# Attention's constants asked for by the loader, its first statistics ahead of the weights' low parts, and zeros sent in the rounds

## The chip, the cores and the metric

The kernel runs on one core of one Trainium2 chip. The metric is the device time of one execution in microseconds (us), lower is better. The core has five engines that run side by side: PE (TensorE, matrix products), DVE (VectorE), ACT (ScalarE), POOL (GpSimd) and SP (SyncE, used here only to ask for transfers). ACT and SP each have a hardware queue for transfers (DMA) between the chip's memory and the on-chip memory. Engines wait for each other, and for transfers, through semaphores.

## The reference

Tokens are 4096 rows of 256 numbers. Three parts follow one another, each with a residual:

```python
x = x + 0.5 * ffn(layernorm(x))          # 16 experts, each takes its best-scored rows, and a shared one
x = x + attn_and_moe(layernorm(x))
x = x + 0.5 * ffn(layernorm(x))
```
The middle part is linear attention over two sequences of 2048 tokens in chunks of 64, then a mixture of 8 experts:
```python
x = rmsnorm(x, norm1) ; q = phi(rope(x@Wq+bq)) ; k = phi(rope(x@Wk+bk)) ; v = x@Wv+bv ; g = sigmoid(x@Wg+bg)
S += k^T v ; Z += sum(k) ; out = g * (q@S) / (q@Z)      # chunk after chunk
x = x + out@Wo + bo
x = x + moe(rmsnorm(x, norm2))           # router_W picks 2 of 8 experts for each token
```

## The kernel before, in words

The program runs its stages one after the other, with a barrier of all engines between them: feed-forward 1 (fronts `f1s`, experts `f1e`), attention (`ma`), the mixture's experts (`me`), feed-forward 2. The change touches attention alone.

Attention works on 32 tiles of 128 tokens. Tile r goes through some twenty steps on four engines. Each engine has its own list of pairs (lag, step), and `rounds` runs over n = 0, 1, 2, ...: in round n it does each step of the list, in the order in which the list has them, for the tile r = n - lag. So an engine's order is fixed by the list; whether it waits is decided by semaphores. The steps that matter here are the first ones:

- `stat(r)` on DVE (lag 0, L1801): mean and variance of a tile, once its load has landed; its last instruction also waits until `norm(r-2)` is done.
- `root(r)` on POOL (lag 1, L1520): three small instructions (`ma_mv`, `ma_rs`, `ma_shift`) that make scale and shift of the normalisation.
- `norm(r)` on ACT (lag 1, L1705): two passes over the tile; the second writes `ma_a`.
- `turn_a(r)` on PE (lag 2, L1597): transposes `ma_a` with the identity `ma_ident` into `ma_ps_ah`.
- `split_at(r)` on ACT and `split_low(r)` on DVE (lag 2, L1714 and L1812): the high and the low part of the transposed tile, `ma_at_hi` and `ma_at_lo`.
- `project_qk(r)` on PE (lag 3, L1612): the first large product, begun with a product of the bias rows (L1606). For r = 0 it also waits for `pick_done`, `bias_done` and `w_lo_done`, that is for the bias's low part and the weights' low parts.

What comes ahead of the rounds:

- ACT asks, on its own queue, for the norm scale, the two halves of the projection weights (`ma_w_raw`, 512 KB each), the bias broadcast to 128 rows (512 KB), then nine constants (L1694: identity 64 KB, rope 256 KB, bo 128 KB, mask 68 KB, wo 256 KB, norm2, router, cst 444.5 KB, router bias), and sends 1280 KB of zeros to the spare rows behind the attention's output (L1696). Only then does it make the high parts of the weights (`ma_w_hi`, L1701) and of the bias (`ma_bias_rows`, L1703).
- SP asks for the 4 MB of `ma_x_all` in ten transfers (L1500), in the order of LOADS: tiles 0 of both sequences (128 KB each), tiles 1 to 3 (384 KB each), then 512 KB each. It first waits until the last rows of the stage before have landed.
- DVE fills `zeros` and some others, makes the weights' low parts (`weights_low`, two instructions of 128x1024, L1888), and starts its rounds. After the first round it makes the bias's low part (`bias_low`, L1882).
- PE, POOL and DVE wait for all nine constants by one semaphore: `const_in` at 16 * 9 (L1577 ahead of all PE's rounds, L1533, L1875).

Of the kernel before, what the change touches and what calls it, by code (L numbers as in the profile page):

```python
# [15 lines left out]
P = 128  # L16
# [1389 lines left out]
def attention(nc, tag, x_in, acc, w, consts, norm2, cst, rb, logits, h_rows, spare, last):  # L1406
# [15 lines left out]
    with Scope(nc, tag) as s:  # L1422
# [30 lines left out]
        ps_num, ps_o = s.ps("ps_num", (P, 2, HW)), s.ps("ps_o", (P, 2, D))  # L1453
        const_in, w_hi_done, w_lo_done, set_up = (s.sem(n) for n in ("const_in", "w_hi_done", "w_lo_done", "set_up"))
        w_in, scale_in, bias_in = [s.sem(f"w_in{k}") for k in range(K)], s.sem("scale_in"), s.sem("bias_in")
        rows_rounded, bias_done, pick_done = s.sem("rows_rounded"), s.sem("bias_done"), s.sem("pick_done")
# [16 lines left out]
        block = s.enter_context(nc.Block(no_gpsimd_drain=True))  # L1473
        N_CONST = 9

        def tile(r):
            return r // 2 + r % 2 * Q
# [7 lines left out]

        def rounds(steps, after_first=None):

            for n in range(T + max(lag for lag, _ in steps)):
                if n == 1 and after_first:
                    after_first()  # L1490
                for lag, step in steps:
                    if 0 <= n - lag < T:
                        step(n - lag)

        @block.sync
        def _(sp):
            last.wait(sp)
            for i, (q0, q1) in enumerate(LOADS):
                for u in range(2):
                    sp.dma_start(x_all[:, u * Q + q0:u * Q + q1], rows_of(x_in, u * Q + q0, q1 - q0)  # L1500
                                 ).then_inc(x_in_s[i][u], 16)
            def store_total(r):
                sp.wait_ge(total_done, r + 1)
                sp.dma_start(rows_of(acc, tile(r)), x_all[:, tile(r):tile(r) + 1]).then_inc(stored, 16)

            def store_h(r):
                sp.wait_ge(h_done, r + 1)
                sp.dma_start(rows_of(h_rows, tile(r)), h[:, r % H_RING:r % H_RING + 1]).then_inc(h_out[r % H_RING], 16)

            rounds([(7, store_total), (9, store_h)])  # L1510
            sp.wait_ge(stored, 16 * T)
            for u in range(H_RING):
                sp.wait_ge(h_out[u], 16 * (T // H_RING))
# [169 lines left out]
        def _(act):  # L1683
# [3 lines left out]
            act.dma_start(bias[:], w["qkvg_b"].to_broadcast([P, 4 * D])).then_inc(bias_in, 16)  # L1687
            for dst, src in ((ident[:], consts[:, C_IDENT:C_IDENT + P]),
                             (rope[:].rearrange("p q c j -> p q (c j)"), w["rope"]),
                             (bo[:], w["bo"].to_broadcast([P, D])),  # L1690
                             (mask[:], consts[:, C_MASK:C_MASK + HW]), (wo[:], w["wo"]),
                             (norm2[:], w["norm2"]), (router_raw[:], w["router"]), (cst[:], consts),
                             (rb[:], w["router_b"].to_broadcast([P, MOE_E]))):
                act.dma_start(dst, src).then_inc(const_in, 16)  # L1694
            act.wait_ge(set_up, 1)
            act.dma_start(spare.rearrange("(t p) d -> p t d", p=P),  # L1696
                          zeros[:, 0:D].unsqueeze(1).to_broadcast([P, MOE_CAP // P, D])).then_inc(spare_out, 16)
            act.wait_ge(scale_in, 16)
            for k in range(K):
                act.wait_ge(w_in[k], 16)  # L1700
                act.activation(w_hi[:, k], w_raw[:, k], ACT.Copy, scale=scale[:, k:k + 1]).then_inc(w_hi_done, 1)  # L1701
            act.wait_ge(bias_in, 16)
            act.copy(bias_rows[:], bias[:]).then_inc(rows_rounded, 1)  # L1703

# [76 lines left out]
            def keep_score(r):  # L1781
                act.wait_ge(score_done, r + 1)
                act.wait_ge(q_turned, min(r + 7, T))
                act.copy(logits[:, tile(r), :], ps_score).then_inc(score_kept, 1)

            rounds([(4, values), (11, keep_score), (5, copy_qt), (4, exp_rot), (3, copy_qk), (6, copy_ot), (10, copy_ht),
                    (2, split_at), (1, norm), (7, sum_squares), (9, normalise_h)])
            act.wait_ge(spare_out, 16)

        @block.vector  # L1790
        def _(dve):
# [20 lines left out]
            def split_low(r):  # L1812
                dve.wait_ge(at_hi_done, r + 1)
                dve.tensor_tensor(at_lo[:, r % 2], ps_a, as_f32(at_hi[:, r % 2]), ALU.subtract).then_inc(at_done, 1)

            def rotate(r):
                u = r % 2
                if r == 0:
                    scale_router()
                dve.wait_ge(qk_copied, r + 1)  # L1820
# [53 lines left out]
            def scale_router():  # L1874
                dve.wait_ge(const_in, 16 * N_CONST)  # L1875
                for k in range(K):
# [8 lines left out]
            def weights_low():  # L1885
                for k in range(K):
# [3 lines left out]

            weights_low()
            rounds([(6, divide), (5, state0), (0, stat), (4, feature), (3, rotate), (5, state1), (2, split_low),
                    (6, add_out)], after_first=bias_low)

# [106 lines left out]
```

## Time and profile before

| | |
|---|---|
| time, median of 3 runs | 2399.43 us (2396.47 to 2401.53) |
| the profiled execution | 2399.88 us, span 2398.1 us |
| PE busy | 2250.6 us, 94% of the span |
| DVE, ACT, POOL busy | 69%, 38%, 36% |
| attention | about 783 to 1066 us of the span |

The span is the time from the first to the last instruction on the core; the profiled execution's own time is 1.8 us longer. Times in the rows are microseconds from the span's start unless marked ns; L12 is line 12 of the kernel before. A row of the timeline has its start, how long it took, the engine (ACTq and SPq are the queues' issuing instructions), the line, the operation with what it writes and reads, and in brackets how long the engine had been idle and who released it.

### The profile page before, as it was taken

Reading aid. Unit: us, or ns where it says so; the run is one execution under the profiler, and the core shown is the slowest. Engines: PE = TensorE matmul, PEld = TensorE weight load, DVE = VectorE, ACT = ScalarE, POOL = GpSimd, SP = SyncE. Lnnn points to the kernel's source line nnn. Section 1 sums busy time; section 2 is a strip of 40 time slices with the busy share of each in tenths; the row PEclk is TensorE's granted clock in tenths of the full one; section 3 lists DMA queues with packets and bytes.
Section 4 is the critical chain, followed back from the end, with each engine's and each line's share of the span. In section 5 each row is a group of like instructions: output and inputs, shape, how many; then the busy total and the mean of one; then the engine's idle time right before and its main releaser. Section 6 shows DMA issues by size and latency. Waiting matters only on the chain. (4 is left out here: it accounts for less than half of the span.)

```text
span 2398.1 us, 37926 instructions
## 1 busy us (share of the span) xinstructions
PE 2250.6 (94%) x13564; PEld 1951.5 (81%) x13564; DVE 1652.5 (69%) x3584; ACT 908.1 (38%) x1704; POOL 872.7 (36%) x920
## 2 busy tenths in 40 slices
PE   6998999999999699976999999977998999999998
PEld 5887888888888477754889999976887888888887
DVE  5775777777776566656766666645775777777775
ACT  5222333333333566641323333425222333333332
POOL 4201233323332677731514444434201323333332
PEclk9998999999999799986989999998998999999999
DMA  5003354444543411012414444444013444544452
GB/s 179 27 27 120 110 134 130 116 133 127 132 112 73 148 34 36 32 57 65 88 40 84 85 85 83 83 61 153 27 36 119 118 131 128 133 112 141 124 134 45
DMA packets 154107, 228.04 MB, mean 95 GB/s; under 512 B 33344, under 2 KB 104512, under 8 KB 153920
## 3 DMA queue, kind: packets, MB, share of 16 engines
q1 hardware_dynamic: 102368, 157.16, 20.9%
q0 software_dynamic: 39936, 55.93, 13.5%
q10 hardware_dynamic: 11616, 12.53, 1.6%
q8 instruction: 109, 1.79, 0.3%
q14 instruction: 78, 0.64, 0.1%
HBM read 171.16 MB, written 54.39 MB: 94 GB/s over the span
## 5 line engine op out<-in xcount | busy, mean ns | idle before, releaser
L1184 ACT ACTIVATE me_act_f<-me_in,me_bias 128x512 f32<-128x512 f32 (+1 forms) x192 | 119.3, 621 | 296.4 <-PE me_in L142 293.0
L1184 ACT ACTIVATE f2e_silu<-f2e_in,f2e_bias 128x512 f32<-128x512 f32 (+1 forms) x136 | 90.3, 664 | 340.2 <-PE f2e_in L142 292.6
L1184 ACT ACTIVATE f1e_silu<-f1e_in,f1e_bias 128x512 f32<-128x512 f32 (+1 forms) x136 | 90.3, 664 | 339.8 <-PE f1e_in L142 291.7
L140 PE MATMUL f1e_in<-f1e_xt_hi,f1e_w_hi 128*128 128x512 f32 (+1 forms) x544 | 208.6, 383 | 3.8 <-DVE f1e_xt_lo L1252 2.3
L140 PE MATMUL f2e_in<-f2e_xt_hi,f2e_w_hi 128*128 128x512 f32 (+1 forms) x544 | 208.3, 383 | 4.1 <-DVE f2e_xt_lo L1252 2.3
L142 PE MATMUL f1e_in<-f1e_xt_hi,f1e_w_lo 128*128 128x512 f32 (+1 forms) x544 | 207.8, 382 | 0.0
L142 PE MATMUL f2e_in<-f2e_xt_hi,f2e_w_lo 128*128 128x512 f32 (+1 forms) x544 | 207.7, 382 | 0.0
L141 PE MATMUL f1e_in<-f1e_xt_lo,f1e_w_hi 128*128 128x512 f32 (+1 forms) x544 | 207.4, 381 | 0.0
L141 PE MATMUL f2e_in<-f2e_xt_lo,f2e_w_hi 128*128 128x512 f32 (+1 forms) x544 | 207.1, 381 | 0.0
L140 PE MATMUL me_down<-me_w_hi,me_act_hi 128*128 128x256 f32 x640 | 183.7, 287 | 0.0
L141 PE MATMUL me_down<-me_w_lo,me_act_hi 128*128 128x256 f32 x640 | 179.8, 281 | 0.0
L142 PE MATMUL me_down<-me_w_hi,me_act_lo 128*128 128x256 f32 x640 | 179.5, 281 | 0.0
L1290 DVE SCALAR_TENSOR_TENSOR f1e_act_f<-f1e_in,f1e_bias,f1e_silu 128x512 f32<-128x512 f32 (+1 forms) x136 | 97.7, 718 | 107.8 <-ACT f1e_silu L1184 82.2
L1290 DVE SCALAR_TENSOR_TENSOR f2e_act_f<-f2e_in,f2e_bias,f2e_silu 128x512 f32<-128x512 f32 (+1 forms) x136 | 97.7, 719 | 107.1 <-ACT f2e_silu L1184 82.1
L1293 DVE CAST me_act_hi<-me_act_f 128x512 fp32r<-128x512 f32 (+1 forms) x192 | 74.5, 388 | 126.9 <-ACT me_act_f L1184 120.6
L1039 POOL DMA_INDIRECT after_moe<-me_out,me_sid x78 | 128.6, 1648 | 84.5 <-DVE me_out L1306 63.0
L1039 POOL DMA_INDIRECT after_ffn<-f1e_out,f1e_sid x62 | 99.5, 1604 | 146.1 <-DVE f1e_out L1306 132.1
L1039 POOL DMA_INDIRECT out<-f2e_out,f2e_sid x62 | 99.4, 1604 | 146.0 <-DVE f2e_out L1306 132.0
L140 PE MATMUL f1e_down<-f1e_w_hi,f1e_act_hi 128*128 128x256 f32 x512 | 147.3, 288 | 0.8 <-DVE f1e_act_lo L1294 0.5
L140 PE MATMUL f2e_down<-f2e_w_hi,f2e_act_hi 128*128 128x256 f32 x512 | 147.3, 288 | 0.8 <-DVE f2e_act_lo L1294 0.5
L140 PE MATMUL me_in<-me_xt_hi,me_w_hi 128*128 128x512 f32 (+1 forms) x384 | 138.5, 361 | 9.6 <-DVE me_act_lo L1294 7.7
L142 PE MATMUL f2e_down<-f2e_w_hi,f2e_act_lo 128*128 128x256 f32 x512 | 144.2, 282 | 0.0
(453 smaller groups left out, 6981.7 us busy)
## 6 DMA issues: line engine op xcount, KB each, us to landing
f_raw<-in_ffn_w SPq DMA_DIRECT2D x256, 384.0 KB, 3.8
m_raw<-in_moe_w SPq DMA_DIRECT2D x64, 256.0 KB, 2.9
f1s_x_all<-in_x SPq DMA_DIRECT2D x8, 512.0 KB, 8.1
after_ffn<-f1s_out SPq DMA_DIRECT2D x8, 512.0 KB, 2.9
after_moe<-ma_x_all SPq DMA_DIRECT2D x32, 128.0 KB, 1.7
m_h<-ma_h SPq DMA_DIRECT2D x32, 128.0 KB, 1.7
f2s_x_all<-after_moe SPq DMA_DIRECT2D x8, 512.0 KB, 8.3
out<-f2s_out SPq DMA_DIRECT2D x8, 512.0 KB, 2.9
```

What stands on the lines that cost most here:

```text
L140: pe.matmul(out, lh, rh, start=first, stop=False, skip_group_check=True)
L141: pe.matmul(out, lh, rl, start=False, stop=False, skip_group_check=True)
L142: return pe.matmul(out, ll, rh, start=False, stop=last, skip_group_check=True)
L1039: pool.indirect_dma_start(out=acc, out_offset=bass.IndirectOffsetOnAxis(ap=sid[:, j:j + 1], axis=0), in_=out_tile(e, b, j), in_offset=None ...
L1184: act.activation(dst[:, st % 2, 0:n], ps_in[st % 2][0][:, 0:n], func, bias=bias[:, b, f:f + 1]).then_inc(silu_done, 1)
L1290: own.step(dve.scalar_tensor_tensor(act_n, ps_in[st % 2][1][:, 0:n], bias[:, b, F_T + f:F_T + f + 1], silu[:, st % 2, 0:n], ALU.add, ALU.m ...
L1293: own.step(dve.tensor_copy(hi_n, act_n))
```

## The change

Five edits, all in `attention`:

1. The nine constants are asked for by SP and not by ACT. Five of them (identity, rope, bo, mask, wo) stand between the first and the second pair of loads and count on `const_in`; the other four (norm2, router, cst, router bias) stand behind all loads and count on a new semaphore `late_in`, for which only `scale_router` waits.
2. The zeros are sent by ACT inside its rounds, behind `keep_score(0)`, in round 11.
3. ACT's copy of the bias (`round_bias`) moves from ahead of the rounds to the start of round 2, behind `norm(0)`.
4. DVE's `weights_low` moves from ahead of the rounds to behind round 0, so behind `stat(0)`; `bias_low` moves from behind round 0 to behind `split_low(0)`, in round 2.
5. DVE's `scale_router` moves from `rotate(0)` (round 3) to `rotate(4)` (round 7).

```diff
-        N_CONST = 9
+        N_CONST, N_LATE = 5, 4
...
         @block.sync
         def _(sp):
             last.wait(sp)
-            for i, (q0, q1) in enumerate(LOADS):
+
+            def load(i):
+                q0, q1 = LOADS[i]
                 for u in range(2):
                     sp.dma_start(x_all[:, u * Q + q0:u * Q + q1], rows_of(x_in, u * Q + q0, q1 - q0)
                                  ).then_inc(x_in_s[i][u], 16)
+
+            load(0)
+            for dst, src in ((ident[:], consts[:, C_IDENT:C_IDENT + P]),
+                             (rope[:].rearrange("p q c j -> p q (c j)"), w["rope"]),
+                             (bo[:], w["bo"].to_broadcast([P, D])),
+                             (mask[:], consts[:, C_MASK:C_MASK + HW]), (wo[:], w["wo"])):
+                sp.dma_start(dst, src).then_inc(const_in, 16)
+            for i in range(1, len(LOADS)):
+                load(i)
+            for dst, src in ((norm2[:], w["norm2"]), (router_raw[:], w["router"]), (cst[:], consts),
+                             (rb[:], w["router_b"].to_broadcast([P, MOE_E]))):
+                sp.dma_start(dst, src).then_inc(late_in, 16)
...
@@ ACT, ahead of its rounds @@
-            for dst, src in ((ident[:], consts[:, C_IDENT:C_IDENT + P]),
-                             (rope[:].rearrange("p q c j -> p q (c j)"), w["rope"]),
-                             (bo[:], w["bo"].to_broadcast([P, D])),
-                             (mask[:], consts[:, C_MASK:C_MASK + HW]), (wo[:], w["wo"]),
-                             (norm2[:], w["norm2"]), (router_raw[:], w["router"]), (cst[:], consts),
-                             (rb[:], w["router_b"].to_broadcast([P, MOE_E]))):
-                act.dma_start(dst, src).then_inc(const_in, 16)
-            act.wait_ge(set_up, 1)
-            act.dma_start(spare.rearrange("(t p) d -> p t d", p=P),
-                          zeros[:, 0:D].unsqueeze(1).to_broadcast([P, MOE_CAP // P, D])).then_inc(spare_out, 16)
             act.wait_ge(scale_in, 16)
             for k in range(K):
                 act.wait_ge(w_in[k], 16)
                 act.activation(w_hi[:, k], w_raw[:, k], ACT.Copy, scale=scale[:, k:k + 1]).then_inc(w_hi_done, 1)
-            act.wait_ge(bias_in, 16)
-            act.copy(bias_rows[:], bias[:]).then_inc(rows_rounded, 1)
+
+            def round_bias():
+                act.wait_ge(bias_in, 16)
+                act.copy(bias_rows[:], bias[:]).then_inc(rows_rounded, 1)
...
@@ ACT, keep_score @@
+                if r == 0:
+                    act.dma_start(spare.rearrange("(t p) d -> p t d", p=P),
+                                  zeros[:, 0:D].unsqueeze(1).to_broadcast([P, MOE_CAP // P, D])).then_inc(spare_out, 16)
...
-                    (2, split_at), (1, norm), (7, sum_squares), (9, normalise_h)])
+                    (2, split_at), (1, norm), (7, sum_squares), (9, normalise_h)], after=(2, round_bias))
...
@@ DVE @@
             def split_low(r):
                 dve.wait_ge(at_hi_done, r + 1)
                 dve.tensor_tensor(at_lo[:, r % 2], ps_a, as_f32(at_hi[:, r % 2]), ALU.subtract).then_inc(at_done, 1)
+                if r == 0:
+                    bias_low()
...
             def rotate(r):
                 if r == 0:
+                    dve.wait_ge(const_in, 16 * N_CONST)
+                if r == 4:
                     scale_router()
...
-            weights_low()
             rounds([(6, divide), (5, state0), (0, stat), (4, feature), (3, rotate), (5, state1), (2, split_low),
-                    (6, add_out)], after_first=bias_low)
+                    (6, add_out)], after=(1, weights_low))
```

Two places of the program, as the engines get their instructions. On DVE, at attention's start behind the fills, the kernel before has:

```order
L1888 SCALAR_TENSOR_TENSOR ma_w_lo<-ma_w_raw,ma_scale,ma_w_hi 128x1024 x2
L1806 BN_STATS ma_stats<-ma_x_all 128x6
L1810 BN_AGGR ma_mv<-ma_stats 128x2
L1882 TENSOR_TENSOR ma_bias_rows<-ma_bias,ma_bias_rows 64x1024
L1806 BN_STATS ma_stats<-ma_x_all 128x6
L1810 BN_AGGR ma_mv<-ma_stats 128x2
L1806 BN_STATS ma_stats<-ma_x_all 128x6
L1810 BN_AGGR ma_mv<-ma_stats 128x2
L1814 TENSOR_TENSOR ma_at_lo<-ma_ps_ah,ma_at_hi 128x256
```

and the changed kernel, at the same place (its line numbers are about 10 to 14 higher):

```order
L1816 BN_STATS ma_stats<-ma_x_all 128x6
L1820 BN_AGGR ma_mv<-ma_stats 128x2
L1902 SCALAR_TENSOR_TENSOR ma_w_lo<-ma_w_raw,ma_scale,ma_w_hi 128x1024 x2
L1816 BN_STATS ma_stats<-ma_x_all 128x6
L1820 BN_AGGR ma_mv<-ma_stats 128x2
L1816 BN_STATS ma_stats<-ma_x_all 128x6
L1820 BN_AGGR ma_mv<-ma_stats 128x2
L1824 TENSOR_TENSOR ma_at_lo<-ma_ps_ah,ma_at_hi 128x256
L1896 TENSOR_TENSOR ma_bias_rows<-ma_bias,ma_bias_rows 64x1024
```

The first pair of statistics now stands ahead of the two `ma_w_lo`, and the bias's low part stands behind `ma_at_lo`, three pairs of statistics later than the weights' parts.

On ACT, at the same place, the kernel before has the nine constants and the zeros ahead of its first computing instruction:

```order
L1687 DMA ma_bias<-in_qkvg_b 128x1024
L1694 DMA ma_ident<-in_consts 128x128
L1694 DMA ma_rope<-in_rope 128x512
L1694 DMA ma_bo<-in_bo 128x256
L1694 DMA ma_mask<-in_consts 128x136
L1694 DMA ma_wo<-in_wo 128x512
L1694 DMA m_norm<-in_norm 128x2
L1694 DMA ma_router_raw<-in_router 128x16
L1694 DMA m_cst<-in_consts 128x889
L1694 DMA m_rb<-in_router_b 128x8
L1696 DMA after_moe<-ma_zeros 128x10x256
L1701 ACTIVATE ma_w_hi<-ma_w_raw,ma_scale 128x1024 x2
```

and the changed kernel:

```order
L1702 DMA ma_bias<-in_qkvg_b 128x1024
L1706 ACTIVATE ma_w_hi<-ma_w_raw,ma_scale 128x1024 x2
L1717 ACTIVATE ma_x_all<-ma_x_all,ma_shift,ma_rs 128x256
L1718 ACTIVATE ma_a<-ma_x_all,ma_shift,ma_rs 128x256
L1710 CAST ma_bias_rows<-ma_bias 128x1024
L1725 CAST ma_at_hi<-ma_ps_ah 128x256
```

The ten requests are gone from here, and the bias's copy stands between the first tile's normalisation and its `ma_at_hi`.

## Rows read from the trace of the kernel before

**Rows 1.** Windows: A:B, length, busy us (count) by engine, granted clock, DMA share, GB/s.

```profile
783.40:799.40 16.00, 2.18 (x4) 1.17 (x4) 6.67 (x15) 4.21 (x5) 3.24 (x7) 0.50 0.97 307
801.10:806.20 5.10, 5.08 (x13) 4.06 (x14) 2.25 (x7) 2.12 (x5) 2.38 (x5) 0.50 1.09 385
820.00:1000.00 180.00, 180.00 (x1038) 137.46 (x1038) 113.85 (x280) 119.31 (x334) 135.77 (x209) 1.00 0.10 33
```

**Rows 2.** Timeline of ACT and PE, 798 to 801.5 us.

```profile
798.21 0.60 ACT L1710 ACTIVATE ma_x_all<-ma_x_all,ma_shift,ma_rs 128x256 f32<-128x256 f32 x1 [3.76 <-POOL ma_shift L1529]
798.71 0.58 ACT L1711 ACTIVATE ma_a<-ma_x_all,ma_shift,ma_rs 128x256 f32<-128x256 f32 x1
799.44 0.66 PE L1602 MATMUL ma_ps_ah<-ma_ident,ma_a 128*128 128x128 f32 x2 [12.80 <-ACT ma_a L1711]
800.14 0.37 ACT L1718 CAST ma_at_hi<-ma_ps_ah 128x256 fp32r<-128x256 f32 x1 [0.84 <-PE ma_ps_ah L1602]
801.12 0.77 PE L1606 MATMUL ma_ps_qk<-ma_bias_rows,ma_pick 128*128 128x512 f32 x1 [1.01 <-DVE ma_at_lo L1814]
```

**Rows 3.** Timeline of DVE, 792 to 801 us.

```profile
792.50 2.48 DVE L1888 SCALAR_TENSOR_TENSOR ma_w_lo<-ma_w_raw,ma_scale,ma_w_hi 128x1024 fp32r<-128x1024 f32 x2 [7.23 <-ACT ma_w_hi L1701]
794.90 0.42 DVE L1806 BATCH_NORM_STATS2 ma_stats<-ma_x_all 128x6 f32<-128x256 f32 x1
...
795.64 1.22 DVE L1882 TENSOR_TENSOR ma_bias_rows<-ma_bias,ma_bias_rows 64x1024 fp32r<-64x1024 f32 x1
...
800.54 0.42 DVE L1814 TENSOR_TENSOR ma_at_lo<-ma_ps_ah,ma_at_hi 128x256 fp32r<-128x256 f32 x1 [0.97 <-ACT ma_at_hi L1718]
```

**Rows 4.** Timeline of POOL: `root(0)` (three rows) and `root(1)` (first and last).

```profile
795.79 1.18 POOL L1525 TENSOR_SCALAR ma_mv<-ma_mv 128x1 f32<-128x1 f32 x1 [12.27 <-DVE ma_mv L1810]
797.05 0.74 POOL L1527 TENSOR_TENSOR ma_rs<-ma_mv,ma_neg_half 128x2 f32<-128x2 f32 x1
797.91 0.26 POOL L1529 TENSOR_SCALAR ma_shift<-ma_rs,ma_mv 128x2 f32<-128x2 f32 x1
798.25 0.22 POOL L1525 TENSOR_SCALAR ma_mv<-ma_mv 128x1 f32<-128x1 f32 x1
...
799.39 0.27 POOL L1529 TENSOR_SCALAR ma_shift<-ma_rs,ma_mv 128x2 f32<-128x2 f32 x1
```

**Rows 5.** Timeline of ACT and its queue, 784 to 794.5 us.

```profile
784.34 0.45 ACTq L1686 DMA_DIRECT2D ma_w_raw<-in_qkvg  x1
...
785.30 0.65 ACTq L1694 DMA_DIRECT2D ma_ident<-in_consts  x1
...
790.38 0.56 ACTq L1696 DMA_DIRECT2D after_moe<-ma_zeros  x1
791.32 2.19 ACT L1701 ACTIVATE ma_w_hi<-ma_w_raw,ma_scale 128x1024 fp32r<-128x1024 f32 x2 [13.25 <-issue]
793.41 1.03 ACT L1703 CAST ma_bias_rows<-ma_bias 128x1024 fp32r<-128x1024 f32 x1
```

**Rows 6.** Waits, 783.4 to 801.2 us: total us, times, longest.

```profile
PEld ma_ps_ah L1602 <- DMA m_rb<-in_router_b: 13.5, 1, 13.5
```

**Rows 7.** Timeline of SP's queue: all ten loads merged, then single ones.

```profile
784.60 16.84 SPq L1500 DMA_DIRECT2D ma_x_all<-after_ffn  x10
...
784.97 0.42 SPq L1500 DMA_DIRECT2D ma_x_all<-after_ffn  x1
...
785.45 0.74 SPq L1500 DMA_DIRECT2D ma_x_all<-after_ffn  x1
```

**Rows 8.** DMA issues of the same single requests: KB, us from issue to landing.

```profile
ma_w_raw<-in_qkvg ACTq DMA_DIRECT2D x1, 512.0 KB, 5.3
ma_x_all<-after_ffn SPq DMA_DIRECT2D x1, 128.0 KB, 6.0
ma_x_all<-after_ffn SPq DMA_DIRECT2D x1, 128.0 KB, 7.2
ma_x_all<-after_ffn SPq DMA_DIRECT2D x1, 384.0 KB, 9.3
```

More of the change, by code:

```diff
@@ L1454, in attention @@
         const_in, w_hi_done, w_lo_done, set_up = (s.sem(n) for n in ("const_in", "w_hi_done", "w_lo_done", "set_up"))
+        late_in = s.sem("late_in")
         w_in, scale_in, bias_in = [s.sem(f"w_in{k}") for k in range(K)], s.sem("scale_in"), s.sem("bias_in")
@@ L1484, in loaded, with rounds @@
             return x_in_s[i][r % 2]
-        def rounds(steps, after_first=None):
+        def rounds(steps, after=None):
             for n in range(T + max(lag for lag, _ in steps)):
-                if n == 1 and after_first:
-                    after_first()
+                if after and n == after[0]:
+                    after[1]()
                 for lag, step in steps:
@@ L1874, in scale_router @@
             def scale_router():
-                dve.wait_ge(const_in, 16 * N_CONST)
+                dve.wait_ge(late_in, 16 * N_LATE)
                 for k in range(K):
```

## The prediction

> **What bounds the kernel now.** I read the windows first [rows 1]. From 820 to 1000 us PE is busy in all of its 180 us, while DVE, ACT and POOL are busy in 114 to 136 of them: once attention's rounds run, PE is the bound, and what these three engines do there costs time only if PE comes to wait for it. From 783.4 to 799.4 us PE is busy for 2.18 us, in four products on zeros: this is attention's start, where nothing else runs on the chip. So the change acts on a start-up chain of some 18 us, once in the program, and what it takes off that chain comes off the end one to one, since PE has the same work behind it.
>
> Then I followed the chain backwards from PE's first large product, at 801.12 us [rows 2]. It waits for `ma_at_lo` (800.54, 0.42 long, so done at 800.96) [rows 3]; that for `ma_at_hi` (800.14) [rows 2], that for the transpose (799.44), that for ACT's `ma_a` (798.71 + 0.58 = 799.29), that for POOL's `root(0)`, done at 797.91 + 0.26 = 798.17 [rows 4], that for DVE's first statistics (794.90, with the aggregate behind them until bias_low starts at 795.64), and those for nothing but their place in DVE's order: behind the two `ma_w_lo` that take 2.48 us from 792.50 [rows 3]. They start when ACT's `ma_w_hi` has begun to come, and ACT could not start before 791.32, since it was issuing requests from 785.30 to 790.94 [rows 5]. Tile 0 itself had landed at 784.60 + 6.0 = 790.60 [rows 7, 8]. Beside this chain stands a second one of nearly the same length: PE's weight load sat until the last of the nine constants was in [rows 6], 13.5 us, to the same 799.4 at which the transpose began. Either edit alone would be worth little; the change shortens both.
>
> **The change, part by part.**
>
> *ACT's ten requests go away.* They took 790.38 + 0.56 - 785.30 = 5.64 us [rows 5]. The second half of the weights lands at 784.34 + 5.3 = 789.64 [rows 5, 8], and each half of `ma_w_hi` takes 2.19 / 2 = 1.1 us, so both are done by about 790.75 in place of 793.5. This alone shortens nothing any more, because the statistics no longer stand behind them.
>
> *First statistics ahead of weights_low.* DVE starts them when tile 0 is in, at 790.60, and they take 795.64 - 794.90 = 0.74 [rows 3]: done at 791.34 in place of 795.64, 4.3 us earlier.
>
> *POOL's root(0).* Here I expect part of it to be given back. In `root(1)` nothing is in the way and the three instructions take 799.39 + 0.27 - 798.25 = 1.41 us, the first of them 0.22 [rows 4]. In `root(0)` the first took 1.18, and ended at 796.97, just behind DVE's bias_low (795.64 + 1.22 = 796.86) [rows 3, 4], an instruction with both inputs in the on-chip memory. I read this as POOL held until DVE was done, plus 0.11. In the changed kernel the two `ma_w_lo`, of the same kind and 1.24 us each, stand right behind the first statistics, from 791.34 to 793.82. POOL's first instruction ends behind the first of them, at 791.34 + 1.24 + 0.11 = 792.69; the second asks at 792.77, is held to 793.82 and takes its 0.74: 794.56; the third, 0.12 later, its 0.26: 794.94. If POOL's first has to wait for both, it is 793.82 + 0.11 + 0.08 + 0.74 + 0.12 + 0.26 = 795.13. If nothing is held, it starts 0.15 behind the statistics (795.79 - 795.64) and is done at 791.34 + 0.15 + 1.41 = 792.90. I take 794.95.
> The Trainium skill bears on this (SBUF — State Buffer, section "SBUF: two separate sides"): DVE and GpSimd share one pair of ports as an exclusive lock; whichever starts first of a DVE instruction with two SBUF inputs and a GpSimd instruction that reads SBUF keeps it for its whole length, and the other blocks. The trace agrees so far (1.18 against 0.22 us); by that rule the change is worth 1.8 us or less, and by the other reading of the same row (a slow first instruction after 12 idle us) it is worth 3.3.
>
> *norm(0), transpose, round_bias.* ACT takes 0.04 to start and 799.29 - 798.21 = 1.08 us [rows 2]: `ma_a` at 796.07. PE's transpose would be done at 796.07 + 0.15 + 0.66 = 796.88. ACT now has the bias's copy in between, 1.03 us [rows 5]: until 797.10, so `ma_at_hi` starts 0.2 us later than it could.
>
> *split_low(0), then bias_low.* `ma_at_lo` starts 0.40 behind `ma_at_hi` [rows 2, 3]: 797.50, done 797.92. `bias_low`, 1.22 us [rows 3], was hidden in DVE's wait for ACT; now it stands on the chain: 799.14, and PE starts 0.16 later (801.12 - 800.96): **799.30, 1.8 us earlier**. Against that, bias_low has two such inputs itself and POOL may be in `root(2)` then; its middle instruction (0.74) [rows 4] would hold bias_low by 0 to 0.74. With all of it PE starts at 800.04, 1.1 us earlier. I take the middle, **1.5 us**.
>
> *Constants on SP's queue.* PE needs the five before the transpose. The bias and tile 0 of the second sequence have landed by 784.97 + 7.2 = 792.17 [rows 7, 8]; behind them stand 64 + 256 + 128 + 68 + 256 = 772 KB. At 385 GB/s [rows 1] that is 2.05 us: 794.2, ahead of `ma_a` at 796.07. Tile 1, whose statistics `stat(2)` stand ahead of split_low(0) on DVE, has 384 KB more, 1.0 us: 795.25, against 785.45 + 9.3 = 794.75 before. It could come up to 797.50 - 0.74 = 796.76 without holding split_low(0). The loads behind these are issued some 3 us later than before, but 1280 KB of zeros no longer share the way with them; their tiles are wanted from round 3 on, which begins only behind PE's first product.
>
> *Zeros and scale_router.* 1280 KB leave the start and go out in round 11, where little else moves: 33 GB/s [rows 1]. Their request costs ACT 0.56 us [rows 5] in a stretch where it is idle for a third. scale_router costs DVE under 1 us in round 7, on an engine that is idle for 37% of this stretch. The late constants land behind all loads: 772 + 3840 + 457 KB behind 792.17 at 385 GB/s are 13.5 us, so 805.7, four rounds before scale_router wants them. I cost these at nothing; with no cover at all they would cost 0.56 + 0.9 = 1.5 us, once.
>
> *Clock.* The granted clock is at its lower level (0.50, 1.2 GHz) for the whole start and for 5.1 us after PE has begun to work, then at the upper (2.4 GHz) [rows 1]. If the rise comes as long after PE's start as before, the gain stays 1.5; if it comes at the same instant, 806.2, the 1.5 us won are worked at half speed and 0.75 is left; if it came at once, 2.5 us more would be won. I take the first.
>
> **Sum.** 1.5 us. The profiled execution would be 2399.88 - 1.5 = 2398.4; it lies 0.45 above the median, so the median would be 2399.43 - 1.5 = 2397.9 us, 0.06% less. A change under 0.2% (4.8 us) cannot be told from none in this kernel, whose three runs lie 5.1 us apart.
>
> **Rivals.** (a) *POOL isn't held.* For it: the 1.18 us row is the first instruction on POOL after 12.27 idle us [rows 4]. Against it: it ends with bias_low. `root(0)` is done at 792.90, `ma_a` at 794.02, the constants bind the transpose (794.2), `stat(2)` holds split_low(0) to 795.25 + 0.74 = 796.0, bias_low ends at 797.64, PE starts at 797.80: 3.3 us less, 2396.1. (b) *The new waits take all of it.* POOL held by both and again, bias_low held, the clock rising at the same instant: 801.12 - 800.2 = 0.9, halved: 2399.0. (c) *Slower: SP's queue.* Its ten loads took 16.84 us to issue, 1.68 each [rows 7], although the first three took 0.33 to 0.74: SP is held when much is asked for. If the five constants take 1.68 each as well, load 1 is issued at 785.4 + 8.4 = 793.8, lands 9.3 later at 803.1 [rows 8], and PE starts 0.74 + 0.42 + 1.22 + 0.16 = 2.5 later, at 805.6: 4.5 us slower, 2403.9. It decides as soon as load 1 lands after 798.6. Against it: the hold came only after five loads, and the constants stand third. (d) *More than the sum*: the clock comes up at once, or the loads' lead carries on into rounds 3 to 6: 4.5 us and more, 2394.9.
>
> **Chances.** Forecast (0.4 to 2.6 us less) 0.55; (a) 0.18; (b), or no change, 0.16; (c) 0.06; (d) 0.05. The range takes in (a) and (b) and the spread of the three runs around the forecast: 2394.6 to 2400.7. Faster by over 0.2%: (d) and a little of (a), 0.07; slower: (c), 0.05; within: 0.88.
>
> **What would show it.** In the changed kernel: first statistics at about 790.7; POOL's `root(0)` 3.5 us long, with its first two instructions at some 1.2 and 1.8 us (a: 1.4 in all); `ma_a` done at 796.1; `ma_at_lo` at 797.5, bias_low right behind it; PE's first large product at 799.3 to 800. PE's weight load waits for ACT or a constant no later than 796. Should `stat(2)` start after 798, (c) is right. The prediction is wrong if PE's first product moves by more than 3.5 us or to the other side, or if PE shows new idle time in rounds 7 or 11.

## The result, and the profile after

Over twelve runs of each, the changed kernel took 2396.23 us (2393.64 to 2398.44) and the kernel before 2399.55 us (2396.47 to 2404.11): 3.3 us less, a ratio of 0.9983 with a 95% interval of 0.9975 to 0.9991, so 2.2 to 6.0 us. It is less than the 0.2% that the prediction called impossible to tell from nothing with three runs; with twelve runs of each the interval leaves out 1, so it is a gain. The profiled execution has a span of 2394.5 us, 3.6 less than before.

All times below that are "from attention's first instruction" are counted from POOL's fill of `ma_neg_half`, since the stages ahead end at different instants from one execution to the next (781.7 to 784.7 us over the profiles of this document). It stands at 783.41 us in the kernel before, and PE's first large product at 801.12 [rows 2]: 17.71 us. In the changed kernel these are 783.74 and 798.49: 14.75 us, **3.0 less**.

The start of attention in the timeline of the changed kernel (start, length, engine, operation, idle time ahead and its releaser), DVE, POOL, ACT and PE merged:

```profile
790.28 0.43 DVE L1816 BATCH_NORM_STATS2 ma_stats<-ma_x_all 128x6 f32<-128x256 f32 x1 [4.68 <-DMA ma_x_all<-after_ffn]
...
790.91 2.45 DVE L1902 SCALAR_TENSOR_TENSOR ma_w_lo<-ma_w_raw,ma_scale,ma_w_hi 128x1024 fp32r<-128x1024 f32 x2
791.18 1.09 POOL L1540 TENSOR_SCALAR ma_mv<-ma_mv 128x1 f32<-128x1 f32 x1 [7.34 <-DVE ma_mv L1820]
792.35 1.61 POOL L1542 TENSOR_TENSOR ma_rs<-ma_mv,ma_neg_half 128x2 f32<-128x2 f32 x1
...
794.08 0.26 POOL L1544 TENSOR_SCALAR ma_shift<-ma_rs,ma_mv 128x2 f32<-128x2 f32 x1
...
794.88 0.58 ACT L1718 ACTIVATE ma_a<-ma_x_all,ma_shift,ma_rs 128x256 f32<-128x256 f32 x1
795.37 1.03 ACT L1710 CAST ma_bias_rows<-ma_bias 128x1024 fp32r<-128x1024 f32 x1
...
795.56 0.43 DVE L1816 BATCH_NORM_STATS2 ma_stats<-ma_x_all 128x6 f32<-128x256 f32 x1 [1.57 <-DMA ma_x_all<-after_ffn]
795.61 0.66 PE L1617 MATMUL ma_ps_ah<-ma_ident,ma_a 128*128 128x128 f32 x2 [8.65 <-ACT ma_a L1718]
...
796.30 0.37 ACT L1725 CAST ma_at_hi<-ma_ps_ah 128x256 fp32r<-128x256 f32 x1
...
796.71 0.42 DVE L1824 TENSOR_TENSOR ma_at_lo<-ma_ps_ah,ma_at_hi 128x256 fp32r<-128x256 f32 x1 [0.36 <-ACT ma_at_hi L1725]
796.89 0.72 POOL L1542 TENSOR_TENSOR ma_rs<-ma_mv,ma_neg_half 128x2 f32<-128x2 f32 x1
...
797.16 1.22 DVE L1896 TENSOR_TENSOR ma_bias_rows<-ma_bias,ma_bias_rows 64x1024 fp32r<-64x1024 f32 x1
...
798.49 0.77 PE L1621 MATMUL ma_ps_qk<-ma_bias_rows,ma_pick 128*128 128x512 f32 x1 [2.22 <-DVE ma_bias_rows L1896]
```

Three things are to be seen here. The statistics now wait for the load alone and start 6.5 us from attention's first instruction, where they stood at 11.5 before [rows 3]. POOL's `root(0)`, right behind them, runs beside the two `ma_w_lo`, and its first two instructions take 1.09 and 1.61 us, where `root(1)` needs 0.22 for its first [rows 4]. And bias_low, which hid in a wait before, is the last link ahead of PE.

Two of the transfers follow, as the issues of single requests (KB, us to landing). The constant wo, issued at 788.15, landed at 794.45, and tile 1, issued at 788.66, at 795.56:

```profile
ma_wo<-in_wo SPq DMA_DIRECT2D x1, 256.0 KB, 6.3
ma_x_all<-after_ffn SPq DMA_DIRECT2D x1, 384.0 KB, 6.9
```

The windows of the changed kernel that stand against those of [rows 1] (length, then busy us and count of PE, PE's weight loads, DVE, ACT and POOL, then granted clock, DMA share and GB/s):

```profile
783.74:795.60 11.86, 2.18 (x4) 1.19 (x5) 5.03 (x13) 3.52 (x5) 4.05 (x7) 0.50 0.92 297
798.50:803.00 4.50, 4.50 (x12) 3.52 (x13) 0.99 (x3) 1.15 (x3) 1.20 (x3) 0.50 1.09 350
820.00:1000.00 180.00, 180.00 (x1038) 137.48 (x1037) 112.72 (x280) 119.75 (x336) 135.04 (x208) 1.00 0.12 40
```

PE is busy for all of 820 to 1000 us as before, so neither the zeros in round 11 nor scale_router in round 7 made it wait. And the lead is carried unchanged as far as the last tile's first projection. These are the 32 products that begin that projection, one for each tile, with the start of the first and of the last; the kernel before, then the changed one:

```profile
L1606 PE MATMUL ma_ps_qk<-ma_bias_rows,ma_pick x32: 395/495/767, 801.1 to 1037.6; 128*128 128x512 f32 x32
```

```profile
L1621 PE MATMUL ma_ps_qk<-ma_bias_rows,ma_pick x32: 392/495/765, 798.5 to 1034.8; 128*128 128x512 f32 x32
```

From the first to the last it is 236.5 and 236.3 us, and between 236.1 and 236.8 in all fourteen profiles of this document. Whatever moves the first of them moves the last one. What comes behind, up to the end of attention, does vary; the part on the clock below says how.

### The profile page after: what moved, and what is told of

The parts are those of the page before. It is cut to its first block and busy times, and to the rows that moved or that the text cites. A ratio compares the mean times of both kernels' runs of the same rounds, so it can differ in the third digit from the quotient of the medians.

```text
span 2394.5 us, 37927 instructions
## 1 busy us (share of the span) xinstructions
PE 2249.3 (94%) x13564; PEld 1950.5 (81%) x13564; DVE 1651.2 (69%) x3584; ACT 907.0 (38%) x1704; POOL 873.1 (36%) x920
## 5 line engine op out<-in xcount | busy, mean ns | idle before, releaser
L141 PE MATMUL f2e_down<-f2e_w_lo,f2e_act_hi 128*128 128x256 f32 x512 | 144.3, 282 | 0.0
```

What stands on the lines that cost most here:

```text
L141: pe.matmul(out, lh, rl, start=False, stop=False, skip_group_check=True)
```

## The experiments

The theory after the result: two chains end at PE's first product, the constants and the first tile, and the requests taken off ACT's queue shorten both; POOL held by DVE gives part of the new order back. The rivals: the order on DVE pays; POOL is merely slow at its first instruction; the gain is the zeros' bytes. The differences looked for are 0.3 to 3 us, so each experiment is read by where PE's first product stands in its one profile, and the times of whole runs come second. A single run's time says nothing here: the kernel before alone took 2394.9 to 2405.1 us over 21 runs. Worked out from the timelines, from attention's first instruction in us:

| kernel | first statistics | transpose | PE's first product | time, us (runs) |
|---|---|---|---|---|
| before | 11.49 | 16.03 | 17.71 | 2399.55 (12) |
| changed | 6.54 | 11.87 | 14.75 | 2396.23 (12) |
| e9, changed again | 6.22 | 11.57 | 15.12 | 2397.25 (1) |
| e1, weights_low ahead of rounds | 8.40 | 12.02 | 15.28 | 2397.39 (1) |
| e2, requests back on ACT | 7.24 | 13.36 | 16.27 | 2397.24 (1) |
| e3, bias early | 6.70 | 12.63 | 14.67 | 2396.68 (11) |
| e4, weights_low a round later | 6.35 | 11.70 | 15.25 | 2394.32 (1) |
| e5, requests alone, old order | 8.29 | 12.83 | 14.50 | 2396.92 (11) |
| e6, zeros back at the start | 7.90 | 13.23 | 17.63 | 2400.20 (1) |
| e7, tile 1's load first | 6.17 | 10.19 | 13.81 | 2395.79 (11) |
| e8, split_low ahead of stat | 7.40 | 12.02 | 13.69 | 2396.47 (11) |
| e10, zeros alone | 11.17 | 16.31 | 18.01 | 2398.51 (1) |
| e11, semaphore alone | 11.69 | 16.23 | 17.90 | 2403.85 (1) |
| e12, order alone | 6.32 | 16.15 | 19.05 | 2400.40 (1) |

First come the three experiments in which one part of the change alone is put into the kernel before.

**e10, the zeros alone.**

```diff
-            act.dma_start(spare..., zeros...)        # ahead of the rounds
+                if r == 0:                            # in keep_score
+                    act.dma_start(spare..., zeros...)
```

> The kernel before with one edit of the change: the zeros are sent by ACT in round 11. Times are of PE's first large product from attention's first instruction, 17.71 us before, 14.75 and 15.12 in two profiles of the changed kernel. Theory (the nine constants stand ahead of the zeros in the same queue, so the last one lands at 15.7 as before): ACT begins its work 0.6 earlier, the constants hold the transpose; PE at 17.5. Rival (the zeros' bytes are what matters, as e6 could be read, where putting them back cost 2.5 to 2.9 us): 15.0 to 15.5.

PE's first product stood at 18.01 us. The tile was ready 0.3 us earlier than before (`ma_a` done at 798.32, 15.55 from the start), and the ninth constant held the transpose:

```profile
799.08 0.69 PE L1602 MATMUL ma_ps_ah<-ma_ident,ma_a 128*128 128x128 f32 x2 [13.09 <-DMA m_rb<-in_router_b]
```

**e11, the semaphore alone.**

```diff
-        N_CONST = 9
+        N_CONST, N_LATE = 5, 4
...
                 if r == 0:                            # in rotate
+                    dve.wait_ge(const_in, 16 * N_CONST)
+                if r == 4:
                     scale_router()                    # now waits for late_in
```
(the last four constants count on `late_in`; all requests stay where they were)

> The kernel before with the four late constants counted on a semaphore of their own and scale_router at rotate(4); all requests stay on ACT's queue in the old order. Theory (two chains of the same length: constants until 15.7 us, ACT's requests, the weights' low parts and the first tile until 15.9): the second chain still holds the transpose, PE at 17.7, no gain. Rival (waiting for all nine was the cost): 14.7, since the fifth constant lands at 12.7.

17.90 us: no gain, and now the other chain holds the same transpose:

```profile
800.59 0.66 PE L1603 MATMUL ma_ps_ah<-ma_ident,ma_a 128*128 128x128 f32 x2 [13.01 <-ACT ma_a L1713]
```

The two rows show what the kernel before was: two chains of nearly the same length. In its own profile the last constant, issued at 789.83, landed at 799.13, and `ma_a` was done at 799.29 [rows 2]:

```profile
789.83 0.51 ACTq L1694 DMA_DIRECT2D m_rb<-in_router_b  x1
m_rb<-in_router_b ACTq DMA_DIRECT2D x1, 4.0 KB, 9.3
```

**e12, the order alone.**

```diff
-            weights_low()
             rounds([...
-                    (6, add_out)], after_first=bias_low)
+                    (6, add_out)], after=(1, weights_low))
```
with round_bias at ACT's round 2 and bias_low behind split_low(0).

> The kernel before with the new order alone: weights_low behind stat(0), round_bias at round 2, bias_low behind split_low(0); all requests on ACT's queue, all nine constants on one semaphore. Theory: the first tile is normalised by 11.3 us from attention's first instruction, but the transpose waits for the ninth constant until 15.8 and bias_low now stands behind it on the chain: PE's first product at 18.9 us, 1.2 later than in the kernel before (17.71). Rival (the order alone wins, since DVE's chain was the longer): 17 or less.

19.05 us, 1.3 later than before. The tile was normalised at 11.05, waited 5 us for the ninth constant, and bias_low (1.22 us) came on top:

```profile
800.43 0.69 PE L1602 MATMUL ma_ps_ah<-ma_ident,ma_a 128*128 128x128 f32 x2 [12.92 <-DMA m_rb<-in_router_b]
```

So this part of the change does harm by itself.

**e5, the requests alone.** The opposite: constants and zeros moved, the two semaphores and scale_router with them, the order on DVE and ACT left as before.

```diff
+            weights_low()
             rounds([(6, divide), (5, state0), (0, stat), (4, feature), (3, rotate), (5, state1), (2, split_low),
-                    (6, add_out)], after=(1, weights_low))
+                    (6, add_out)], after=(1, bias_low))
```
(against the changed kernel; round_bias ahead of ACT's rounds as well)

> The kernel before with the requests alone changed: the five and the four constants by SP, the zeros in round 11, and scale_router at rotate(4) as in the changed kernel; weights_low ahead of the rounds, round_bias ahead of them and bias_low behind round 0 as before. Theory: ma_w_lo done at 8.5 us behind attention's first instruction, statistics at 9.2; bias_low (9.6 to 10.8) holds root(0), done at 12.1; PE's first product at 15.0 us, against 14.75 in the changed kernel and 17.71 before. So the requests alone are 2.7 of the 3.0 us. Rival (the new order on DVE is needed for the gain): 17 us.

14.50 us, 3.2 less than before and no later than the changed kernel; in time 0.9986 of before (0.9977 to 0.9995). POOL's first instruction is held here too, but by bias_low, and only once:

```profile
791.65 1.18 POOL L1540 TENSOR_SCALAR ma_mv<-ma_mv 128x1 f32<-128x1 f32 x1 [9.09 <-DVE ma_mv L1822]
792.91 0.74 POOL L1542 TENSOR_TENSOR ma_rs<-ma_mv,ma_neg_half 128x2 f32<-128x2 f32 x1
```

**e1, weights_low back ahead of the rounds**, all else as changed.

```diff
+            weights_low()
             rounds([(6, divide), (5, state0), (0, stat), ...
-                    (6, add_out)], after=(1, weights_low))
+                    (6, add_out)])
```

> The changed kernel with one edit undone: DVE's weights_low stands ahead of its rounds again, as in the kernel before. Measure: PE's first large product, counted from attention's first instruction (POOL's fill of ma_neg_half); 17.71 us in the kernel before, 14.75 in the changed one. Theory (the requests taken off ACT pay, the order on DVE hardly): the high parts come by 7.2 us behind that instruction, so the two ma_w_lo are done at 8.5, the statistics at 9.2, and POOL's root(0) then runs unhindered in 1.4 us (3.2 in the changed kernel), done at 10.8 against 10.6. PE starts at 15.0 us, 0.2 later than the changed kernel. Rival (the statistics ahead of weights_low are what pays): root(0) keeps its 3.2 us and PE starts at 16.7.

The statistics start 1.9 us later than in the changed kernel, `root(0)` is not held, and the transpose stands at 12.02 against 11.87: what the order wins in the statistics (1.9 us), POOL gives back (1.7). PE's product, at 15.28, came later than 15.0 because tile 1's load landed at 12.84, a thing that the next runs show to vary.

**e2, the requests back on ACT**, the order and the semaphores as changed.

```diff
-            for dst, src in (...five...): sp.dma_start(...)
-            for dst, src in (...four...): sp.dma_start(...)
+            for dst, src in (...nine...): act.dma_start(...)
+            act.dma_start(spare..., zeros...)
```

> The changed kernel with the nine constants and the zeros asked for by ACT at the start again, as before; the two semaphores (five constants early, four late), the place of weights_low, round_bias and bias_low stay as changed. Theory (ACT's queue brings the fifth constant only 12.7 us behind attention's first instruction, and ACT's own work starts at 7.9): the transpose waits for the constants, round_bias and bias_low stand behind it, and PE's first product is at 15.8 us, against 14.75 in the changed kernel and 17.71 before. Rival (the reordering on DVE and ACT and the split semaphore are all of the gain): 14.75. Rival (nothing helps without the move of the requests): 17.7 or later.

16.27 us: half of the gain is gone. Half is also still there, 1.4 us against the kernel before, although each of the two parts left in was worth nothing or less by itself: the semaphore 17.90 (e11), the order 19.05 (e12). With the semaphore split the transpose no longer waits for the ninth constant, and so the earlier tile is of use. The fifth constant holds the transpose:

```profile
797.72 0.69 PE L1609 MATMUL ma_ps_ah<-ma_ident,ma_a 128*128 128x128 f32 x2 [10.13 <-DMA ma_wo<-in_wo]
```

**e6, the zeros back at the start.**

```diff
+            act.wait_ge(set_up, 1)
+            act.dma_start(spare..., zeros...)        # behind the bias, ahead of w_hi
```
(and out of `keep_score`)

> The changed kernel with the 1280 KB of zeros sent by ACT at the start again, behind the bias and ahead of the weights' high parts. Theory (what counts is bytes that share the way with the constants and tile 1): from 8.4 us behind attention's first instruction the zeros take half of the transfers, so the fifth constant lands at 12.6 in place of 10.7 and tile 1 at 14.7 in place of 11.8; stat(2) holds split_low(0), and PE's first product is at 17.3 us, nearly that of the kernel before (17.71). Rival (the zeros were hidden at the start as well): 14.75 as in the changed kernel.

17.63 us, 2.5 to 2.9 later than the changed kernel. wo, issued at 788.27, took 8.5 us to land in place of 6.3 and held the transpose to 13.2; tile 1 was in at 15.19 and held split_low(0) (tile 0 was late as well, 7.90, but `ma_a` was done at 13.1, ahead of wo):

```profile
796.82 0.66 PE L1617 MATMUL ma_ps_ah<-ma_ident,ma_a 128*128 128x128 f32 x2 [10.00 <-DMA ma_wo<-in_wo]
798.78 0.43 DVE L1816 BATCH_NORM_STATS2 ma_stats<-ma_x_all 128x6 f32<-128x256 f32 x1 [3.58 <-DMA ma_x_all<-after_ffn]
```

In e10 moving the zeros gave nothing, since on ACT's queue they stood behind all nine constants. With the constants on SP's queue they take half of the way: from 790 to 796 us the two queues moved 0.99 MB (SP's) and 1.15 MB (ACT's) in e6, and 1.84 and 0.27 MB in the changed kernel. The same edit is worth nothing or 2.9 us, by which queue the constants are in.

**e4, weights_low one round later.**

```diff
-                    (6, add_out)], after=(1, weights_low))
+                    (6, add_out)], after=(2, weights_low))
```

> The changed kernel with DVE's weights_low one round later, behind stat(1), so that no DVE instruction with two inputs in the on-chip memory runs while POOL does root(0). Theory (POOL is held by such DVE instructions): root(0)'s first instruction takes 0.22 us in place of 1.09, its second 0.72 in place of 1.61, the whole 1.4 in place of 3.2. Rival (POOL's first instruction after idle time is slow in itself): the first still takes 1.1 us. PE's first product: DVE now has weights_low, done at 11.5 us behind attention's first instruction, and stat(2), whose load lands at 11.8, ahead of split_low(0), so I expect 14.3 us against 14.75, not the 1.8 us that root(0) wins.

`root(0)` and, behind it, the first two instructions of `root(1)`, in e4:

```profile
789.40 0.26 POOL L1540 TENSOR_SCALAR ma_mv<-ma_mv 128x1 f32<-128x1 f32 x1 [7.15 <-DVE ma_mv L1820]
789.74 0.74 POOL L1542 TENSOR_TENSOR ma_rs<-ma_mv,ma_neg_half 128x2 f32<-128x2 f32 x1
790.60 0.26 POOL L1544 TENSOR_SCALAR ma_shift<-ma_rs,ma_mv 128x2 f32<-128x2 f32 x1
791.08 1.16 POOL L1540 TENSOR_SCALAR ma_mv<-ma_mv 128x1 f32<-128x1 f32 x1 [0.22 <-DVE ma_mv L1820]
792.33 1.61 POOL L1542 TENSOR_TENSOR ma_rs<-ma_mv,ma_neg_half 128x2 f32<-128x2 f32 x1
```

`root(0)`'s first instruction, after 7.15 idle us, takes 0.26, so idle time does not make it slow; the slow ones moved to `root(1)`, along with the two `ma_w_lo` (790.91 to 793.36). POOL is held by DVE. The 1.7 us won there are not seen by PE: the constants hold the transpose to 11.70, and tile 1's statistics stand ahead of split_low(0), in e4:

```profile
794.96 0.43 DVE L1816 BATCH_NORM_STATS2 ma_stats<-ma_x_all 128x6 f32<-128x256 f32 x1 [1.60 <-DMA ma_x_all<-after_ffn]
```

I had expected 14.3 and got 15.25, a miss of 1.0 us, by which tile 1's load landed later than I had taken (12.8 for 11.8).

**e3, the bias early.** round_bias ahead of ACT's rounds, bias_low right behind weights_low.

```diff
-                if r == 0:
-                    bias_low()
...
-                    (6, add_out)], after=(1, weights_low))
+                    (6, add_out)], after=(1, lows))        # weights_low(), bias_low()
```

> The changed kernel with the bias handled early: ACT's round_bias ahead of its rounds, DVE's bias_low right behind weights_low. PE's first product is at 14.75 us behind attention's first instruction in the changed kernel, of which 1.22 us is bias_low on the chain and some 0.2 round_bias. Theory: the bias is in at 8.6 us and its copy done at 9.6, bias_low runs from 9.6 to 10.8 while POOL ends root(0), which it holds by 0.4 us; PE starts at 13.8 us, 0.9 less. In the time of the kernel 0.9 us less than the changed one, about 4 us less than before. Rival (something else binds, tile 1's statistics or the constants): 14.5 or more, and no difference to the changed kernel.

14.67 us: the rival was right in this profile. bias_low is off the chain, but it held POOL's `root(0)` once more, beside the two `ma_w_lo` (0.87 us for `ma_shift` in place of 0.26), and tile 1 landed at 13.44. In time 0.9990 of before (0.9981 to 0.9999), not to be told from the changed kernel.

**e9, the changed kernel again.** No edit.

> The changed kernel once more, unaltered, with a profile of its own, to see how far one profile's start can be trusted. In the changed kernel's profile tile 1's load landed 11.8 us behind attention's first instruction; in e1, e3, e4 and e5, which ask for the same bytes in the same order, stat(2) could start only at 12.8 to 13.4. If that is scatter of the transfers, this run lands anywhere from 11.8 to 13.4 and PE's first product from 14.75 to 15.4. If it is caused by the order on DVE and ACT in those four, it lands at 11.8 again and PE starts at 14.75.

Tile 1's statistics could start at 12.68 and PE at 15.12:

```profile
796.84 0.43 DVE L1816 BATCH_NORM_STATS2 ma_stats<-ma_x_all 128x6 f32<-128x256 f32 x1 [2.74 <-DMA ma_x_all<-after_ffn]
```

So the landing of that load varies by about a microsecond in one and the same program, and the changed kernel's start is 14.75 to 15.12. Differences below 0.5 us in the table mean nothing, and one near a microsecond says something only where a row names the wait behind it.

**e7, tile 1's load first, and e8, split_low ahead of stat.** Both built from what held PE in the runs so far. The identity gets a semaphore of its own and PE waits for the other four constants only at its first use of wo; round_bias stands ahead of ACT's rounds, and `lows` is weights_low and bias_low.

```diff
             load(0)
+            sp.dma_start(ident[:], consts[:, C_IDENT:C_IDENT + P]).then_inc(ident_in, 16)
+            load(1)
-            for dst, src in ((ident...), (rope...), (bo...), (mask...), (wo...)):
+            for dst, src in ((rope...), (bo...), (mask...), (wo...)):
...
-            rounds([... (6, add_out)], after=(1, weights_low))
+            rounds([... (6, add_out)], after=(2, lows))
```
and in e8 besides
```diff
-            rounds([(6, divide), (5, state0), (0, stat), (4, feature), (3, rotate), (5, state1), (2, split_low),
+            rounds([(6, divide), (5, state0), (4, feature), (3, rotate), (5, state1), (2, split_low), (0, stat),
```

> Built from the changed kernel: tile 1's pair of loads stands ahead of rope, bo, mask and wo in SP's queue, behind the identity, which gets a semaphore of its own (PE waits for the other four only at its first use of wo); round_bias ahead of ACT's rounds; weights_low and bias_low both behind stat(1). Times are from attention's first instruction. Theory (in the runs so far stat(2), which waits for tile 1's load until 12.8 to 13.4 us, and the constants at 11.7 held split_low(0)): tile 1 lands by 10.5; root(0), not held, is done at 8.7; weights_low and bias_low end at 12.4, stat(2) at 13.1, split_low(0) at 13.5; PE's first product at 13.65 us against 14.75 in the changed kernel. In the kernel's time 1 us less than the changed one, too little to tell apart by the times alone. Rival (loads land as late as before): 14.5 or more.

> As e7, and in DVE's list split_low stands ahead of stat, in all rounds. Theory: split_low(0) no longer waits behind stat(2) and its load at all; it starts when bias_low is done, at 12.4 us behind attention's first instruction, PE's first product at 12.95, 0.7 before e7 and 1.8 before the changed kernel. Rival for the later rounds: stat comes later in each round, POOL and ACT get the next tile later, and PE waits in the rounds; then the first product comes early and the last logits no earlier than in e7.

e7: 13.81 us as expected, 0.9 to 1.3 before the changed kernel. The transpose is at 10.19, and DVE's own work (weights_low, bias_low, stat(2)) is what remains. e8: 13.69 in place of 12.95; tile 0 landed late (7.40), stat(1) and weights_low followed closely, and `ma_w_lo` (from 792.90) held the last instruction of `root(0)`:

```profile
793.04 1.25 POOL L1545 TENSOR_SCALAR ma_shift<-ma_rs,ma_mv 128x2 f32<-128x2 f32 x1
```

The times are 0.9984 (0.9975 to 0.9993) and 0.9986 (0.9977 to 0.9995) of before. Neither beats the changed kernel (0.9983) in its time; whether the microsecond at the start reaches the end could not be measured. e8's rival (stat later in each round costs in the rounds) isn't borne out: from PE's first product to the last logits e7 and e8 both take 265.0 us, as does the kernel before. (The changed kernel took 261.6 and 263.1; the part on the clock below has the reason.)

## Why the prediction was right, and where it was off

**Two chains of nearly the same length, the change shortens both.** Right, and shown by e10 and e11: neither edit by itself gave anything (18.01 and 17.90 against 17.71), and each profile names the chain that was left.

**ACT's requests go away.** Right in size (first `ma_w_hi` at 788.59 in place of 791.32), but I said that this "alone shortens nothing any more, because the statistics no longer stand behind them". With the old order it is what shortens everything: e5 has the whole gain without the new order. The 4.3 us that the working gave to "first statistics ahead of weights_low" do come in the statistics (e12 has them at 6.32 in place of 11.49), but what PE gets of them depends on the rest: in the kernel before the order loses 1.3 us (e12), with the semaphore split as well it wins 1.4 (e2), and with the requests moved it adds nothing measurable (e5 and e1 against the changed kernel). No run has the requests moved without the split semaphore, so those two are not told apart.

**POOL's root(0) is held by the two `ma_w_lo`.** Right: forecast 1.2 and 1.8 us for its first two instructions, measured 1.09 and 1.61, and e4 took the rival (a slow first instruction) away with 0.26. The rule of the Trainium skill that was cited (SBUF — State Buffer, "SBUF: two separate sides") agrees with these rows, where DVE was first. The other half of it, that a POOL instruction which starts first holds DVE, did not come true for `ma_rs` and bias_low (next paragraph). Rival (a), worth 3.3 us without a hold, is refuted as a mechanism, though the kernel's time came out at its number.

**The size: 1.5 us forecast, 3.0 and 2.6 measured in two profiles at PE's first product, 3.3 (2.2 to 6.0) in the time.** The 3.3 us are more than the 0.4 to 2.6 to which the forecast gave its chance of 0.55; the stated range holds them because it also took in rival (a) and the spread of the runs. That 2396.2 us is the number of (a), whose mechanism is not there, is luck. Three terms were mis-sized, all against the change. PE was to start 16.2 us from attention's first instruction (799.62 - 783.41) and did at 14.75. Tile 0 was in after 6.5 us in place of 7.2 (0.7). `root(0)` took 3.16 us from its first start to its end in place of 3.45 (0.3). The hold of bias_low by POOL, for which I took 0.3 between 0 and 0.74, was 0: the row shows `ma_rs` running from 796.89 to 797.61 while bias_low runs from 797.16 for its usual 1.22. The rest is smaller overlaps; `ma_at_hi` started 0.69 behind the transpose in place of 0.88, for one.

**The constants and tile 1.** wo was to land 10.8 us from the start (794.2) and did at 10.7; tile 1 at 11.8 and did at 11.8 in this profile, 12.7 in e9. The sum of bytes by 385 GB/s behind the last known landing was good to a tenth of a microsecond in this profile and to one microsecond in e9.

**Slower by SP's queue (c).** It did not happen: the five constants took 0.43 to 0.67 us each to issue. But its mechanism, tile 1's load ahead of split_low(0) in DVE's order, is there: split_low(0) started 0.7 us later in e9 and 1.6 us later in e6 than 0.4 us behind its `ma_at_hi`.

**Zeros and scale_router at no cost.** Right: PE is busy in all of 820 to 1000 us. The zeros landed 5.2 us after their issue at 852.02. What I had not seen is what they cost at the start if left there (e6).

**The clock.** The upper level came 4.8 us behind PE's first product (803.3) where it had come 5.1 behind it before, so the gain was kept, as taken. Towards attention's end it falls back at an instant that differs between profiles of one program. The same window in the changed kernel and in e9, the same program:

```profile
1055.00:1059.00 4.00, 2.56 (x18) 1.75 (x17) 0.00 (x0) 2.74 (x11) 0.92 (x2) 1.00 0.29 99
```

```profile
1055.00:1059.00 4.00, 2.84 (x12) 1.95 (x12) 0.00 (x0) 2.22 (x9) 1.48 (x3) 0.65 0.39 131
```

and, as far behind PE's first product as the first of them, in the kernel before:

```profile
1057.63:1061.63 4.00, 3.08 (x13) 2.27 (x14) 0.21 (x1) 2.29 (x8) 1.65 (x3) 0.50 0.20 66
```

PE has gaps there in all three, 64%, 71% and 77% busy. From PE's first product to the last logits it is 261.6 us in the changed kernel, 263.1 in e9 and 265.0 in the kernel before, 261.5 to 265.0 over all fourteen profiles, the longer the earlier the clock falls; what sets that instant was not tested. So 1.5 us between two profiles of one program, and 3.4 between those of the two kernels, come from this stretch, and one profile's span (3.6 us less here) says little of a change of this size. Nor do the whole times show how much of their 3.3 us is the start; its 2.6 to 3.0 us lie inside their interval. The prediction left this out.

## What to carry to other kernels

Where an engine waits for two things, look up both arrivals before crediting an edit: here each chain alone was worth nothing, and of the five edits the ones that moved requests, bytes and semaphores were enough for all of the gain (e5). An instruction moved "into the shade" should be checked for what it holds: the weights' two low parts beside POOL's three tiny instructions cost 1.7 of the 1.9 us that the earlier statistics had won. And where the transfers are busy throughout (DMA shares of 0.92 and 0.97 at this start), the landing of what is needed can be summed from the bytes ahead of it; 1280 KB that nobody waits for cost up to 2.9 us when they shared the way, and nothing when they stood behind.

## What the runs showed of the hardware

- POOL and DVE hold each other unevenly. A DVE instruction with two inputs in the on-chip memory (`ma_w_lo`, bias_low) held POOL's small instructions until it ended, in every case: `ma_mv` took 1.07 to 1.18 us in place of 0.22 to 0.26, `ma_shift` 0.70 to 1.25 in place of 0.26, `ma_rs` 1.61 to 1.74 in place of 0.72. POOL's `ma_rs` (128x2, 0.72 us), begun first, did not hold DVE's bias_low: 1.22 us with it in the changed kernel and in e12, 1.22 without it. A longer one did: in the changed kernel POOL's `ma_rot` (128x512) ran 1.27 us from 815.04, and DVE's `ma_div`, begun at 815.13, took 1.47 us in place of 0.42. What makes the difference was not tested.
- Each of the nine constants cost its engine 0.43 to 0.92 us to ask for over the fourteen profiles, in the kernel before 0.51 for the router bias's 4 KB and 0.64 for rope's 256 KB, so there the ten requests on ACT's queue were 5.6 us of an engine that had work to do. Where a queue had much outstanding it was longer: norm2, 1 KB, behind all loads on SP's queue, took 1.41 us in the changed kernel, and single loads of 512 KB in the kernel before 2.5 to 3.0.
- The same load in the same program landed 11.8 and 12.7 us into the stage.
